# A linear-attention and expert block on eight cores: key sums and value bias through a column of ones, halved weight means, an earlier last gate, and new orders

## What was changed

- The last of the 256 channels of the normalised tokens is replaced by a column of ones. As the channels of a normalised token add up to zero, its part of the values is kept by subtracting the last row of the value weights from every other row (on POOL, with a further transfer `wv_row` of 128 KB), and the value bias stands in the place of that last row. The last row of the product `xk` is then the key sums; a matmul with a matrix whose last row is ones spreads it over the partitions. The key additions on POOL and the two matmuls of `value_bias` go.
- Weight means: DVE adds the two halves of the weights first, and the mean is one matmul in place of two.
- The gate of the last tile goes ahead of the last two expert groups of the tile before, and its weights are chosen one step earlier. The last tile's results are added in one chain on DVE, with the bias ahead of experts 3 to 7; the chain that ACT began goes.
- The orders of the lists of all four engines in stage one are new, and POOL takes over two pieces of the split of the expert weights.

```diff
+LAST = (0, 1, 2, "biases", 3, 4, 5, 6, 7)
...
-DVE_PIECES = (0, 1, 2, 3, 4, 5)
+DVE_PIECES = (1, 3, 4, 5)
...
             sp.dma_start(wv_t[:, :, :], wv).then_inc(ld_wv, 16)
+            sp.dma_start(wv_last[:, :], wv_row).then_inc(ld_wv, 16)
...
+            gp.memset(n1[:, :, C - 1:C], 1.0).then_inc(ones_col_set, 1)
+            gp.memset(last_row[:, :], 0.0).then_inc(last_row_set, 1)
+            gp.wait_ge(last_row_set, 1)
+            gp.affine_select(out=last_row[:, :], in_=last_row[:, :], compare_op=ALU.not_equal, fill=1.0, base=1 - P,
+                             pattern=[[0, P]], channel_multiplier=1).then_inc(last_row_set, 1)
...
-            def add_up_keys(p):
-                gp.wait_ge(k_set, p + 1)
-                if p > 1:
-                    gp.wait_ge(k_acc_step, p - 1)
-                gp.tensor_tensor(k_acc[:, :], k_o[:, pair(0)] if p == 1 else k_acc[:, :], k_o[:, pair(p)],
-                                 ALU.add).then_inc(k_acc_step, 1)
-
-            def fold_keys():
-                gp.wait_ge(k_acc_step, PAIRS - 1)
-                gp.tensor_tensor(k_fold[:, :], k_acc[:, 0], k_acc[:, 1], ALU.add).then_inc(k_fold_set, 1)
+            def value_weights():
+                gp.wait_ge(ld_wv, 32)
+                for k, rows in enumerate((P, P - 1)):
+                    gp.tensor_tensor(wv_b[0:rows, k], wv_t[0:rows, k], wv_last[0:rows, :], ALU.subtract).then_inc(wv_b_set, 1)
...
+                    if s < TILES - 1:
+                        add_seventh(s - 1)
+                stack_weights(s)
+                if s == TILES - 1:
                     add_seventh(s - 1)
-                stack_weights(s)
...
+            add_bias(0)
             scale_input(0)
             scale_input(1)
             scale_input(2)
-            add_bias(0)
             scale_input(3)
-            add_up_keys(1)
-            add_up_keys(2)
-            add_up_keys(3)
-            fold_keys()
-            gp.wait_ge(qz_dve, 1)
+            experts_low(0)
+            value_weights()
+            experts_low(2)
             experts_low(6)
             dot_queries(1)
+            scale_tokens(0)
             experts_low(7)
-            scale_tokens(0)
+            gp.wait_ge(qz_dve, 1)
             scale_queries(1)
+            dot_queries(2)
             scale_tokens(1)
             add_bias(1)
-            dot_queries(2)
...
-            act.dma_start(b_v[:, :], b_value).then_inc(ld_bv, 16)
+            act.dma_start(wv_b[P - 1:P, K2 - 1, :], b_value).then_inc(ld_bv, 16)
...
-                    act.activation(n1[:, t], x_tok[:, t], ACT.Identity, bias=shift1[:, t:t + 1],
+                    act.activation(n1[:, t, 0:C - 1], x_tok[:, t, 0:C - 1], ACT.Identity, bias=shift1[:, t:t + 1],
                                    scale=rstd1[:, t:t + 1]).then_inc(n1_set, 1)
...
-            def start_odd_chain():
-                t = TILES - 1
-                act.wait_ge(w_scale_set, t + 1)
-                act.wait_ge(experts_done, 4 * t + 1)
-                act.activation(acc_last[:, 1], expert_columns(t, 1), ACT.Copy, scale=w_scale[:, t % 2, 1:2]).then_inc(odd_set, 1)
...
-                if s == TILES - 1:
-                    gate_exp(s)
...
                 if s < TILES - 1:
                     scale_pair(s)
-                else:
-                    start_odd_chain()
                 if s > 0:
                     bias_out(s - 1)
+                if s == TILES - 2:
+                    gate_exp(s + 1)
...
+            experts_high(0)
+            experts_high(1)
+            output_weights()
+            keys_exp(2)
             normalise(2)
-            keys_exp(2)
-            experts_high(0)
+            keys_exp(3)
+            experts_high(2)
             normalise(3)
-            keys_exp(3)
-            experts_high(1)
-            experts_high(2)
-            output_bias()
+            biases_high()
             experts_high(3)
             queries_exp(0)
-            output_weights()
-            products_out()
-            key_sums_out()
             experts_high(4)
             experts_high(5)
+            products_out()
             experts_high(6)
+            output_bias()
+            key_sums_out()
+            queries_out(0)
             queries_exp(1)
-            queries_out(0)
             mix_out()
+            token_power(0)
+            tokens_high(0)
             experts_high(7)
             queries_exp(2)
-            biases_high()
-            token_power(0)
-            tokens_high(0)
-            token_power(1)
             gate_exp(0)
             queries_exp(3)
+            token_power(1)
...
+            def weight_pairs(n):
+                dve.wait_ge(ld_w[n], 16)
+                dve.tensor_tensor(w_pair[:, n], wkq_t[:, n, 0], wkq_t[:, n, 1], ALU.add).then_inc(w_pair_set, 1)
...
+            def step_before_last():
+                s = TILES - 2
+                gate_choice(s)
+                add(s, 0, x2[:, s % 4])
+                tokens_low(s + 1)
+                add(s, 1)
+                add(s, 2)
+                gate_logits(s + 1)
+                gate_choice(s + 1)
+                add(s, 5)
+                add(s, 6)
...
-                even, odd, odd_sum = acc_last[:, 0], acc_last[:, 1], p_g[:, GC:GC + C]
-                gate_choice(t)
-
-                def add_last(e, chain, base, source, ready, own=0):
-                    need(dve, last_step, own)
-                    dve.wait_ge(experts_done, 4 * t + ready)
-                    dve.scalar_tensor_tensor(chain, source, w_scale[:, i, e:e + 1], base, ALU.mult, ALU.add).then_inc(last_step, 1)
+
+                def add_last(e, source, ready, to=None, base=None):
+                    need(dve, last_step, LAST.index(e))
+                    need(dve, experts_done, ready and 4 * t + ready)
+                    dve.scalar_tensor_tensor(acc_last[:, :] if to is None else to, source, w_scale[:, i, e:e + 1],
+                                             acc_last[:, :] if base is None else base, ALU.mult, ALU.add).then_inc(last_step, 1)
 
                 dve.wait_ge(w_scale_set, t + 1)
-                dve.scalar_tensor_tensor(even, p_g[:, GC:GC + C], w_scale[:, i, 0:1], x2[:, t % 4], ALU.mult, ALU.add).then_inc(last_step, 1)
-                dve.wait_ge(odd_set, 1)
-                add_last(2, even, even, expert_columns(t, 2), 1, 1)
-                add_last(3, odd, odd, expert_columns(t, 3), 2)
-                add_last(4, even, even, expert_columns(t, 4), 2, 2)
-                add_last(5, odd_sum, odd, expert_columns(t, 5), 3, 3)
-                dve.wait_ge(last_step, 5)
-                dve.tensor_tensor(even, odd_sum, even, ALU.add).then_inc(last_step, 1)
-                add_last(6, even, even, p_sixth, 4, 6)
-                dve.wait_ge(last_step, 7)
+                add_last(0, p_g[:, GC:GC + C], 0, base=x2[:, t % 4])
+                add_last(1, expert_columns(t, 1), 1)
+                add_last(2, expert_columns(t, 2), 1)
+                dve.wait_ge(last_step, LAST.index("biases"))
                 dve.wait_ge(be_done, TILES)
-                dve.tensor_tensor(even, p_o[:, 0:C], even, ALU.add).then_inc(last_step, 1)
-                dve.wait_ge(last_step, 8)
-                dve.wait_ge(experts_done, 4 * t + 5)
-                dve.scalar_tensor_tensor(y[:, t], expert_columns(t, 7), w_scale[:, i, 7:8], even,
-                                         ALU.mult, ALU.add).then_inc(last_step, 1)
+                dve.tensor_tensor(acc_last[:, :], p_o[:, 0:C], acc_last[:, :], ALU.add).then_inc(last_step, 1)
+                add_last(3, expert_columns(t, 3), 2)
+                add_last(4, expert_columns(t, 4), 2)
+                add_last(5, expert_columns(t, 5), 3)
+                add_last(6, p_sixth, 4)
+                add_last(7, expert_columns(t, 7), 5, to=y[:, t])
 
             dve.memset(cen_n[:, :], -1.0 / C).then_inc(ones_set, 1)
             dve.memset(ones[:, :], 1.0).then_inc(ones_set, 1)
+            weight_pairs(0)
             weights_in(0)
             input_stats(0)
             keys_out(0)
             input_stats(1)
+            input_stats(2)
             keys_map(0)
-            input_stats(2)
+            weight_pairs(1)
             keys_out(1)
-            keys_out(2)
             input_stats(3)
             keys_map(1)
+            keys_out(2)
             weights_in(1)
+            keys_out(3)
             keys_map(2)
-            keys_out(3)
             keys_map(3)
             queries_in(0)
-            experts_low(0)
             queries_map(0)
             experts_low(1)
-            experts_low(2)
             experts_low(3)
-            input_means()
+            experts_low(4)
             dot_queries(0)
             denominator_sums(0)
             invert_denominators(0)
             scale_queries(0)
             mask_kv()
             queries_in(1)
+            experts_low(5)
+            input_means()
             queries_map(1)
             queries_in(2)
             residual(0)
```

(100 more changed lines are left out.)

## The program it belongs to

```python
def ln(v, axis, eps): return (v - mean(v, axis)) / sqrt(var(v, axis) + eps)

# x: (8, 256, 32, 32), seen as 1024 tokens of 256 channels for each image
n = ln(x, channels, 1e-6)
Q, K = elu(n @ wq.T + bq) + 1, elu(n @ wk.T + bk) + 1    # 8 heads of 32 channels
V = (n @ wv.T + bv) / L
KV = einsum("bhld,bhlv->bhdv", K, V)
Z = 1 / (einsum("bhld,bhd->bhl", Q, K.sum(tokens)) + 1e-6)
x = x + (einsum("bhld,bhdv,bhl->bhlv", Q, KV, Z) * L) @ wo.T + bo

t = ln(x, channels, 1e-5)
gate = softmax(t @ W_gate + b_gate)                      # 8 experts
weights = max(gate - 0.25 * sigmoid(t @ W_thr + b_thr), 0)
weights = weights / sum(weights)
x = x + einsum("etf,te->tf", einsum("td,edf->etf", t, W_exp) + b_exp, weights)
```

## The kernel as it stood

| | before |
|---|---|
| median of 5 runs | 97.05 us (96.02 to 107.83) |
| the profiled execution's own time | 96.12 us |
| its span in the profile, slowest core | 93.3 us (cores 92.6 to 93.3) |
| PE busy | 89.2 us, 96% of the span |
| DVE busy | 67.6 us, 72% |
| POOL busy | 57.9 us, 62% |
| ACT busy | 44.1 us, 47% |
| chain that ended last, by engine | PE 93%, DVE 3%, issue 1% |

### Profiler output for the unedited kernel

One profiled execution on the slowest core, in us unless ns is written; L12 is line 12 of the kernel. 1 busy time (PEld: TensorE's weight loads), 2 busy tenths in 40 slices (PEclk: granted clock), 3 DMA queues, 4 the chain that ended last, 5 costly groups with the idle time before them and its releaser, 6 DMA issues.

```text
span 93.3 us, 1666 instructions; the slowest of 8 cores (92.6 to 93.3 us)
## 1 busy us (share of the span) xinstructions
PE 89.2 (96%) x460; PEld 75.9 (81%) x460; DVE 67.6 (72%) x225; ACT 44.1 (47%) x130; POOL 57.9 (62%) x117
## 2 busy tenths in 40 slices
PE   5999999999999999999999999999999999999960
PEld 5578888888788888888878889889889789788860
DVE  1015989959686699799798968875865775778890
ACT  3121469799563950840745264155173254254310
POOL 6403388987005696692679998779918638538450
PEclk9999999999999999999999999999999999999997
DMA  2979999981000000000000100001000001001002
GB/s 40 259 167 319 302 241 283 325 307 54 7 0 4 0 0 0 4 4 0 7 0 0 56 0 31 25 4 56 7 0 32 25 0 54 2 0 55 1 16 97
DMA packets 4091, 6.49 MB, mean 70 GB/s; under 512 B 402, under 2 KB 1523, under 8 KB 4084
## 3 DMA queue, kind: packets, MB, share of 16 engines
q1 hardware_dynamic: 4080, 6.40, 23.4%
q10 hardware_dynamic: 4, 0.00, 0.0%
HBM read 5.36 MB, written 1.05 MB: 69 GB/s over the span
## 4 chain that ended last, share of the span: by engine, by line
PE 93%; DVE 3%; issue 1%
PE bank L853 71%; PE bank L902 7%; PE bank L870 2%; PE bank L864 2%; PE bank L944 2%; PE bank L961 2%; PE bank L885 1%; DVE acc_last L784 1%; PE bank L917 1%; PE bank L932 1%; PE bank L1015 1%; PE bank L1027 1%; PE bank L924 1%; PE bank L910 1%; DVE bank L784 1%
## 5 line engine op out<-in xcount | busy, mean ns | idle before, releaser
L853 PE MATMUL bank<-we_hi,n_hi 128*128 128x512 f32 (+2 forms) x82 | 23.9, 373 | 0.0
L853 PE MATMUL bank<-we_hi,n_lo 128*128 128x512 f32 (+2 forms) x82 | 21.9, 348 | 0.0
L853 PE MATMUL bank<-we_lo,n_hi 128*128 128x512 f32 (+2 forms) x82 | 21.7, 346 | 0.0
L853 PEld LDWEIGHTS bank<-we_hi,n_lo 128*128 128x128 f32 x82 | 14.2, 189 | 2.2 <-DVE n_lo L697 0.2
L853 PEld LDWEIGHTS bank<-we_lo,n_hi 128*128 128x128 f32 x82 | 14.2, 188 | 2.0
L744 DVE SCALAR_TENSOR_TENSOR acc<-bank,w_scale,acc 128x256 f32<-128x256 f32 x28 | 13.5, 481 | 3.0 <-PE bank L853 2.6
L853 PEld LDWEIGHTS bank<-we_hi,n_hi 128*128 128x128 f32 x82 | 13.6, 189 | 1.5
L488 ACT ACTIVATE square<-x 128x256 f32<-128x256 f32 x8 | 3.3, 418 | 14.9 <-DVE x L691 14.8
L365 POOL TENSOR_TENSOR triple<-bias_sum,b_term 128x256 f32<-128x256 f32 x7 | 5.1, 733 | 6.8 <-ACT b_term L532 6.8
L853 PE MATMUL bank<-mix,q_turn 128*128 128x258 f32 x32 | 8.3, 380 | 0.0
L853 PE MATMUL bank<-q_w,x_in 128*128 128x256 f32 x32 | 8.0, 382 | 0.0
(11 more groups left out here) (122 smaller groups left out, 182.1 us busy)
## 6 DMA issues: line engine op xcount, KB each, us to landing
we_raw<-in_w_gated SPq DMA_DIRECT2D x3, 512.0 KB, 11.8
x_in<-in_x_cm SPq DMA_DIRECT2D x4, 256.0 KB, 6.6
x_tok<-in_x_tm SPq DMA_DIRECT2D x4, 256.0 KB, 6.8
out_x<-y SPq DMA_DIRECT2D x8, 128.0 KB, 1.7
we_raw<-in_w_gated SPq DMA_DIRECT2D x1, 522.0 KB, 10.4
wkq_t<-in_wk SPq DMA_DIRECT2D x1, 256.0 KB, 2.7
wkq_t<-in_wq SPq DMA_DIRECT2D x1, 256.0 KB, 7.9
wo_raw<-in_wo SPq DMA_DIRECT2D x1, 256.0 KB, 10.6
```

Of the source, the lines that this page charges most:

```text
L853: m = pe.matmul(to, a, b, start=first and n == 0, stop=last and n == len(terms) - 1)
```

## A guess before measuring

PE was taken to bound the kernel, busy 96% of the span. At most 1.9 us saved, less 1.0 us of waiting, left about 0.9 us: 97.05 becomes 96.1 us, between 94.9 and 97.3.

## On the chip

Slower: a run takes 9.9% more time than it did.

| | before | after |
|---|---|---|
| median of the timed runs | 96.58 us (95.75 to 107.83, 10 runs) | 105.59 us (105.12 to 105.84, 6 runs) |
| ratio, 95% interval | | 1.099 (1.092 to 1.107) |
| the profiled execution's own time | 96.12 us | 105.54 us |
| spans of the eight cores | 92.6 to 93.3 us | 93.4 to 93.9 us on four, 102.5 to 103.0 us on four |
| PE busy, slowest core | 89.2 us, 96% | 99.0 us, 96% |

The kernel came out 9.9% slower, where 1% faster was forecast. The view of the cores of the profiled execution shows where that lies: span, and mean granted clock of TensorE as a share of the full 2.4 GHz.

A forecast was written before the change was run, and what follows sets the result against it.

The forecast's parts named there:

- strongest way to a slower time: Stage one: ScalarE's new order delays normalised tokens and key-products copy another 1.5 us, giving 97.6 us; over 1% slower: 0.12.
- Removed matmul time: On PE's chain: value-bias matmuls 0.64 us, key mean 0.45 us and query mean 0.45 us go, together about 1.5 us.
- the key mean: Start of PE's chain: four records become two, saving 0.9 us at the slow rate, of which half, 0.45 us, counts.
- the slow rate of the start: PE's start: 0.45 us a record, 0.225 us from 7.45 us on; holds until about the same moment whatever stands there.
- the most to be had: Whole kernel: removed matmul time and the end together save at most 1.9 us; if the copy comes in time, 95.1 us.
- The end: After PE's last matmul: the last addition starts some 0.06 us after it, saving 0.35 us.
- The wait given back: Stage one: ScalarE puts output weights and two 0.55 us casts before the key-products copy, so PE stands about 1.0 us.
- The query mean's saving: Query weight mean on PE: four records become two, saving 0.45 us at the fast rate.
- these other joints close to even: Stage one outside the key-products copy: the other joints were expected to be close to even, with no term in the sum.
- that stage unchanged: Stage two: the steps of the middle tiles were expected to stay as they are, with no term in the sum.

## Looking back

### Why the prediction was wrong

**Main cause of the measured 9.9%.** TensorE bounds the kernel (busy 96% of the span), and in 13 of 14 recorded launches of the change one or two pairs of cores ran it at a mean granted clock of 0.83; in the traced launch it fell to 0.81 between 10.1 and 11.0 us and stayed there. The slowest core sets the time. In one launch full-clock cores spanned 93.4 to 93.9 us and low ones 102.5 to 103.0 us, with the same program. The one launch with no low core took 96.47 us, beside 95.75 to 97.22 us for the full-clock launches of the kernel before. At equal clock nothing of the 9.9% is left: on a chip that mostly grants the full clock, full-clock launches of the change took 1.001 of the time of the kernel before (0.997 to 1.005), and on a chip that granted 0.83 to all cores of both kernels it took 0.992 (0.989 to 0.996).

The Trainium skill, page "TensorE: Matmul & The Clock Gate", section "Seeing it yourself", describes a peak-current limit that takes a whole die to 13/16 of the clock, 1.95 GHz, under dense matmuls of several cores. The level agrees with the 0.81 of the windows here. The whole die does not: in the traced launch cores 0 and 1 kept 1.000 while 2 and 3, of the same die, had 0.83.

**How much of it the code did.** The low clock does not need the change: the kernel before had it in 3 of its 10 timed launches, by their times of 106.59 to 107.83 us, and on one chip in all. The counts say that its frequency depends on the code as well. Next to the kernel before in the same call, the change was low in 5 of 13 launches against 1 of 23, and with two more warm-up matmuls in 6 of 12 against 1 of 35. Two parts stand out, both at work before the fall: the halved key mean, which brings the first dense matmuls forward by 0.5 us on the mean of the cores (0.8 in the median), and GpSimd's 1.27 us addition of the residual bias at 7.1 us, beside those matmuls. With either taken back the change was low in 1 of 13 and 1 of 10; the halved mean alone in the kernel before gave 1 of 12; the two together in the kernel before 8 of 12 against 4 of 17. That fits a cause that needs both. It is not settled: the single withdrawals ran on a chip where the change itself did not run (its form with two more warm-up matmuls, low in 6 of 12, did), the low launches come in bunches, and how these parts act (a sum of currents is the obvious guess) was not measured. That as many as 13 of 14 were low is thus probably in part the code, and in part the chip and the moment: the same kernel was low in 5 of 13 and in 12 of 12 launches on two other occasions.

**Which step of the forecast failed.** It forecast 96.1 us (94.9 to 97.3) and had one clock for both kernels in its sum. The step that missed is the unspoken one that TensorE's clock after the start would be what the trace of before showed; the runs showed a granted clock of 0.83 on some cores in 13 of 14 launches, worth some 9 us. The kernel before had itself given 107.83 us in one of five runs; that number was on the table and got no term and no chance. Its strongest way to a slower time, 97.6 us through a ScalarE order that delays the normalised tokens and the copy of the key products, is not what made the 105.59 us. But that mechanism was there at the full clock, where it ate the gain, as the points below on the wait show.

**Removed matmul time, forecast 1.5 us, of which 0.45 us for the key mean: about right.** The forecast took the slow rate of the start to end at the same moment whatever stands there, and so counted half of the mean's 0.9 us. In the traces that moment differs from core to core in both kernels, and the key projections began 0.54 us earlier on the mean of the eight cores (0.94 us earlier on the two cores set side by side, 6.35 against 7.29 us, which flatters the change by the choice of cores). How much of the removed time counts is seen only at 0.83, where TensorE waits for others hardly at all: there core spans fell from 104.5 to 102.9 us in the median, 1.6 us of the 1.9 us named as the most to be had, and the launch from 106.89 to 105.99 us. That this 0.90 us equals the net forecast is luck, as the forecast had reached it by a wait that did not occur there.

**The end, forecast 0.35 us: right.** The gap from the last matmul's end to the last addition shrank from 0.41 to 0.10 us, 0.31 us saved.

**The wait given back, forecast 1.0 us at the copy of the key products: right engine, mostly the wrong place, and far too small.** At the full clock TensorE stood 0.46 us at that copy and 1.11 us five microseconds earlier, for the normalised tokens of pair 2. All told, from its first key projection to the first attention it took 26.09 us where the kernel before took 24.38, though 1.1 us of matmul time had been taken out of that stretch (0.43 us of the query mean, 0.64 us of the value bias): some 2.8 us were given back, not 1.0. The largest part is the tokens of pair 2: eight query projections and the pause behind them took 3.01 us (17.55 to 20.56), 1.72 before. The query mean's saving was lost at once: the two first `add_keys` and the query mean together took 4.23 us (13.32 to 17.55) where they had taken 4.32 (14.23 to 18.55), since the second had to wait for its keys. The forecast called these other joints close to even. It also read ScalarE's list wrongly: the output weights stood ahead of that copy before the change as well. What is new is that they and two casts, whose weights were still in flight, stand ahead of the exponentials and tokens of pair 2: 0.83 and 0.36 us of waiting for transfers, besides about 2.7 us of work. Some 0.4 us came back in stage two, where from the first attention to TensorE's last matmul 58.25 us passed against 58.65, though the forecast had that stage unchanged. The runs do not show why. So at the full clock no gain is left: core spans were 93.6 against 93.2 us in the median, where 0.9 us less was expected.

**Nor is it ScalarE's list alone.** With that list in its old order the 1.0 us wait for the tokens went and a 1.0 us wait for the scaled queries came, behind a weight split of VectorE that waited for ScalarE's casts; the time at the full clock stayed at 0.999 of the kernel before (0.994 to 1.005). The new lists of the engines hold each other, and one of them put back on its own moves the wait instead of ending it.

### What to carry to other kernels

When TensorE is busy 96% of the span on all eight cores, look at the granted clock of every core in every launch, not at one profile: 0.83 on one pair of cores costs 8 to 11 us of 96, more than any reordering of this study gave, and changes of about 1 us at the start went with a shift in how often it came. Judge the code by cores and launches of equal clock, on the same chip and in the same call, and then say separately how often each kernel falls. And for each entry moved ahead in an engine's list, ask for the landing time of what it reads, not only for its own duration: in-order lists hand that wait to all that stands behind.

### What the runs showed of the hardware beyond what was expected

- The clock fell in pairs of neighbouring cores, 0 and 1, 2 and 3, 4 and 5 or 6 and 7, never one core alone; mostly one pair in a launch, at times two (three times the two of one die), on one chip all four. In the traced launch it fell to 0.81 and stayed there to TensorE's last matmuls.
- The low clock, 0.81, did not lengthen all of TensorE's work alike. Eight query projections of stage one took 1.22 times as long (1.72 and 2.10 us); the stretch from the first attention to the last matmul took 58.25 us on a full-clock core and 66.38 us on a low one of the same launch, 1.14 times. Why the second is less was not measured.
- Chips differ widely: the same kernel before was low in 1 of 35, 1 of 23, 4 of 17 and 23 of 23 launches on four chips.
- A lower clock hid faults of order. At 0.83 TensorE had no wait on core 3 of the changed kernel after its first instructions, at the full clock some 1.7 us of listed waits in stage one; the same change was worth 0.8% at one clock and nothing at the other.
